# A gated convolution and attention block on eight cores: one VectorE operation per elu, and the attention's setup in parts

## Chip, cores and metric

The kernel runs on all 8 cores of one Trainium2 chip. The metric is the device time of the slowest core in microseconds; the time before is the median of 3 runs. The cores exchange nothing: core 2b + h computes channels 64h to 64h + 63 of the output of image b, and both cores of an image do most of the work ahead of that in full.

## The reference

`x` has 4 images of 64x64 tokens with 128 channels. Cut to what is computed:

```python
c1 = conv3x3(elu(x), W1) + b1
a, b = split(conv3x3(c1, W2) + b2)        # 128 + 128 channels
c3 = a * sigmoid(b)
q, k, v = c3 @ Wq + bq, c3 @ Wk + bk, c3 @ Wv + bv       # 4, 4 and 16 wide
e = exp(q @ k.T / 4 - rowmax) * strictly_causal
att = e @ v / (sum(e) + 1e-10)
t = x + c3 + tile(att, 8) @ W3 + b3       # eight heads with the same att
z = layernorm(t);  t = t + (z @ z.T) @ z
z = layernorm(t)
# 64 experts pick 8 tokens each by softmax over tokens, pool them,
# run a gelu MLP (128 -> 512 -> 128) and add the result back, weighted
```

Since the eight heads have the same input, `tile(att, 8) @ W3` is `att` times the sum of W3's eight blocks of 16 rows. `elu(x)` is x above zero and exp(x) - 1 below.

## The kernel before

The 4096 tokens of an image are cut into 8 groups (`GROUPS`) of 512 tokens, which are 8 rows of the image. Channels lie on the partitions. A convolution is done in a form with fewer products: pairs of pixels are turned into four "forms" (`make_forms`, lines 420, 422, 423), and each operand is split into a high part and the rest (`high_x` on ScalarE, line 1107; `low_x` on VectorE, line 1314; the same for c1 with lines 1125 and 1349, `high_c` and `low_c`), so that three products give nearly full precision. W1 and W2 are prepared in the same way at the start (`make_weights`, lines 427 to 431, on VectorE for W1 and GpSimd for W2; copies on ScalarE; low parts on VectorE, lines 1244 to 1252). All products of the convolutions are of line 718: `c1` for the first convolution, `c2b` and `c2a` for the two halves of the second. One run of 12 chunks makes a "sum" half and an "own" half in two PSUM banks. ScalarE copies the sum half (`copy_m`, line 1116), GpSimd adds and subtracts (`add_m`, lines 1718 and 1719), VectorE makes pixels of both halves (`pixels`, line 1331 for c1, line 1336 for c2b and c2a). `tanh` (ScalarE, line 1130), its scale (VectorE, line 1490) and `gate` (GpSimd, line 1730) make c3.

The elu of group g has two stages. `exp_x` on ScalarE waits for the load of x and writes exp(x) (line 1097). `elu` on VectorE takes min(., 1) - 1 (TENSOR_SCALAR, line 1300), waits for it, and then computes max(x, 0) plus that (SCALAR_TENSOR_TENSOR, line 1302). `forms_x` follows, on VectorE for groups 0 to 3 and on GpSimd for the others.

The attention of a group: `qkv` (TensorE line 773, ScalarE line 1137, VectorE lines 1359 and 1362), `v` (lines 781, 1369), scores of q and k whose row maxima VectorE takes (`max`, lines 791 and 1381), `negmax`, `fold` (TensorE line 868) and `foldq` (VectorE line 1408), which put the negated maximum into the operand; then scores again (line 813), exponentials (ScalarE line 1148) and values (line 843). `mix` (line 857) multiplies with the summed W3 in `w3s`. `gram` (line 876) turns the normalised tokens, and ScalarE's `turned` (line 1163) copies them to `zt`; the first 1024 columns of `zt` hold W3 until then.

The order of work is one list for all engines, made by `plan()`: `attention_steps()` gives the attention's order by hand, `conv_steps()` the convolutions', and `plan()` weaves the second into the first by `SLACK` so that each group's c3 is there when `qkv` is due. Each engine walks the list and does the stages that it has a function for; semaphores carry all dependencies. An engine does its own stages strictly in that order. `qkv(0)` comes after the first 9 of the 12 chunks of c1 of group 3, and ("ready",) stands just before it.

In ("ready",) VectorE waits for the small weights and does five operations: the last column of `w3s` (line 1285), the sum of W3's eight blocks (TENSOR_REDUCE, line 1286), a factor on `wqs` (line 1287) and two columns `hb` of scaled biases (lines 1288 and 1289), the last of which raises `s_set`. TensorE and ScalarE wait for `s_set` in their own ("ready",), ahead of `qkv(0)`. The placing of `tanh(0)` (three chunks after the end of c2b of group 0) and of `foldq(0)` (after the first maxima) matters for the change.

Of the kernel before, what the change touches and what calls it, by code (L numbers as in the profile page):

```python
# [28 lines left out]
ALU = mybir.AluOpType  # L29
# [111 lines left out]
def attention_steps():  # L141
# [5 lines left out]
    out += [("foldq", 0)]  # L147
# [46 lines left out]
def conv_steps():  # L194
# [12 lines left out]
    for n, (k, g, part) in enumerate(runs):  # L207
        def later(d, *steps):
            out[min(n + 1 + d, len(runs))] += steps
        if part == HALF - 1:  # L210
            later(COPY_LATER, ("copy_m", k, g), ("add_m", k, g))
        if part == CHUNKS - 1:
            later(PIX_LATER, *([("small",)] if (k, g) == ("c1", 0) else []), ("pixels", k, g))
            if k == "c1":
                later(FC_LATER, ("forms_c", g))
                later(HC_LATER if g != 1 else 8, ("high_c", g))
                later(1 + (HC_LATER if g != 1 else 8), ("low_c", g))
            if k == "c2b":
                later(TANH_LATER, ("tanh", g))
            if k == "c2a":  # L220
                later(GATE_LATER, ("gate", g))
# [50 lines left out]
def program(nc, x_cm, x_nat, w1, w2, wqkv, columns, w3, b3, gate_wt,  # L272
# [29 lines left out]
    with ctx:  # L302
# [147 lines left out]
        s_rows = semaphore("rows_zeroed")  # L450

# [4 lines left out]
        elu_min = signal("elu_min")  # L456
# [229 lines left out]
        def _(pe):  # L686
# [162 lines left out]
            def mix(g):  # L849


                pe.wait_ge(a_out.sem, a_out.at(g))
# [200 lines left out]
        def _(act):  # L1053
# [35 lines left out]
            def exp_x(g):  # L1089
# [7 lines left out]
                act.activation(elu_rows(g)[:, rows, 1:1 + IW], xi[:, g % 2, rows, :], ACT.Exp).then_inc(elu_exp.sem, 1)  # L1097
# [62 lines left out]
            def turned(g):  # L1160

                act.wait_ge(mmm.sem, mmm.at(midx[("zt", g)]))
# [70 lines left out]
        def _(dve):  # L1233
# [46 lines left out]
            def ready():  # L1280
# [4 lines left out]
                dve.tensor_copy(w3s[:, C:C + 1], con[:, K_DEN:K_DEN + 1])  # L1285
                dve.tensor_reduce(w3s[:, 0:C], zt[:, 0:HEADS * C].rearrange("p (h c) -> p c h", h=HEADS), AX.X, ALU.add)
# [3 lines left out]
                                         in1=con[:, K_LOW:K_LOW + 1], op0=ALU.mult, op1=ALU.mult).then_inc(s_set, 1)  # L1290
                dve.wait_ge(s_set, 1)
                dve.wait_ge(s_rows, 1)

            def elu(g):
# [5 lines left out]
                dve.tensor_scalar(e, e, 1.0, -1.0, ALU.min, ALU.add).then_inc(elu_min.sem, 1)  # L1300
                dve.wait_ge(elu_min.sem, elu_min.at(g))
                dve.scalar_tensor_tensor(out=e, in0=xi[:, g % 2, rows, :], scalar=0.0, in1=e, op0=ALU.max,
                                         op1=ALU.add).then_inc(elu_out.sem, 1)
# [183 lines left out]
            def gate_scale(g):  # L1487
# [5 lines left out]
                      "ready": ready, "forms_c": forms_c, "tanh": gate_scale, "elu": elu, "forms_x": forms_x,  # L1493
# [380 lines left out]
```

## Time and profile before

| | us |
|---|---|
| median of 3 runs | 400.93 (399.23 to 400.96) |
| the profiled execution | 400.35 |
| its span, slowest core (7) | 398.4 |
| spans of the eight cores | 393.0 to 398.4 |
| TensorE busy | 344.1 (86%) |
| VectorE busy | 270.5 (68%) |
| ScalarE busy | 161.2 (40%) |
| GpSimd busy | 131.1 (33%) |

The page averages over stages with different limits: convolution setup to about 45 us, convolutions with attention woven in to about 240 us, attention alone to about 318 us, then the second layer. The chain of work that ended last can be followed back to 240 us only, so for the stages that the change touches the timeline and the waits are what is to be read. In a timeline row the columns are start, duration, engine, line, operation, output and inputs, shape, count, and in brackets the idle time of that engine just before it and what ended it. PE is TensorE, DVE VectorE, ACT ScalarE, POOL GpSimd. PEclk is the granted clock as a share of 2.4 GHz.

### The profile page before, as it was taken

Reading aid. Unit: us, or ns where it says so; the run is one execution under the profiler, and the core shown is the slowest. Engines: PE = TensorE matmul, PEld = TensorE weight load, DVE = VectorE, ACT = ScalarE, POOL = GpSimd, SP = SyncE. Lnnn points to the kernel's source line nnn. Section 1 sums busy time; section 2 is a strip of 40 time slices with the busy share of each in tenths; the row PEclk is TensorE's granted clock in tenths of the full one; section 3 lists DMA queues with packets and bytes.
Section 4 is the critical chain, followed back from the end, with each engine's and each line's share of the span. In section 5 each row is a group of like instructions: output and inputs, shape, how many; then the busy total and the mean of one; then the engine's idle time right before and its main releaser. Section 6 shows DMA issues by size and latency. Waiting matters only on the chain. (4 is left out here: it accounts for less than half of the span.)

```text
span 398.4 us, 6378 instructions; the slowest of 8 cores (393.0 to 398.4 us)
## 1 busy us (share of the span) xinstructions
PE 344.1 (86%) x2364; PEld 254.1 (64%) x2364; DVE 270.5 (68%) x624; ACT 161.2 (40%) x273; POOL 131.1 (33%) x149
## 2 busy tenths in 40 slices
PE   4656798797899999997998998999988886698995
PEld 1556798797797887785876664655533685376322
DVE  4999956694776977756867968989831348673023
ACT  2443424241414433433434544556577327722001
POOL 5464476876673353330230121110210027400000
PEclk9668699998989999998999999999999999889998
DMA  7610100300000000000000006917900079619902
GB/s 181 181 41 2 34 33 2 86 0 0 2 2 0 29 0 28 0 2 27 2 1 28 0 2 174 317 63 221 331 3 2 3 213 321 239 52 322 338 30 107
DMA packets 8031, 34.03 MB, mean 85 GB/s; under 512 B 1344, under 2 KB 1984, under 8 KB 4800
## 3 DMA queue, kind: packets, MB, share of 16 engines
q1 hardware_dynamic: 8000, 33.62, 26.6%
q8 instruction: 19, 0.31, 0.3%
q14 instruction: 12, 0.10, 0.1%
HBM read 32.57 MB, written 1.05 MB: 84 GB/s over the span
## 5 line engine op out<-in xcount | busy, mean ns | idle before, releaser
L1381 DVE TENSOR_REDUCE mpart<-ps 128x1 f32<-128x512 f32 (+2 forms) x144 | 86.2, 637 | 24.8 <-PE ps L791 23.8
L1148 ACT ACTIVATE ex<-ps 128x512 f32<-128x512 f32 (+1 forms) x136 | 75.0, 586 | 69.2 <-PE ps L813 52.3
L718 PE MATMUL ps<-cp,w2s 128*128 128x256 f32 (+1 forms) x576 | 93.7, 301 | 3.8 <-issue 2.5
L718 PEld LDWEIGHTS ps<-cp,w2s 128*128 128x128 f32 x576 | 83.9, 202 | 11.0 <-issue 6.3
L813 PE MATMUL ps<-qm,kst 128*128 128x512 f32 (+2 forms) x144 | 52.9, 400 | 4.8 <-DVE kst L1362 2.6
L791 PE MATMUL ps<-kst,qst 128*128 128x512 f32 (+2 forms) x144 | 56.0, 408 | 0.7 <-DVE kst L1362 0.6
L718 PE MATMUL ps<-xp,w1s 128*128 128x256 f32 (+1 forms) x252 | 40.9, 315 | 7.7 <-DVE xp L1314 7.0
L718 PEld LDWEIGHTS ps<-xp,w1s 128*128 128x128 f32 x252 | 37.0, 213 | 12.7 <-issue 7.6
L843 PE MATMUL ps<-ex,vs 128*17 128x512 f32 (+2 forms) x288 | 38.4, 562 | 2.9 <-ACT ex L1148 2.9
L813 PEld LDWEIGHTS ps<-qm,kst 128*128 128x128 f32 x144 | 26.2, 190 | 19.3 <-ACT ex L1148 8.5
L791 PEld LDWEIGHTS ps<-kst,qst 128*128 128x128 f32 x144 | 27.1, 193 | 15.1 <-ACT ex L1148 7.7
L1743 POOL TENSOR_SCALAR rs<-mv 128x4 f32<-128x4 f32 x8 | 1.8, 227 | 96.0 <-issue 83.0
L1718 POOL TENSOR_TENSOR p<-p 128x256 f32<-128x256 f32 x24 | 19.9, 827 | 37.2 <-ACT p L1116 37.2
L1116 ACT ACTIVATE p<-ps 128x512 f32<-128x512 f32 x24 | 14.3, 595 | 42.8 <-PE ps L718 42.8
L1719 POOL TENSOR_TENSOR p<-p 128x256 f32<-128x256 f32 x24 | 20.2, 844 | 0.0
L1336 DVE SCALAR_TENSOR_TENSOR p<-ps,cols,p 128x512 f32<-128x512 f32 x16 | 12.0, 748 | 11.5 <-PE ps L718 4.2
L1730 POOL TENSOR_TENSOR c<-p 128x512 f32<-128x512 f32 x8 | 10.5, 1307 | 26.2 <-DVE p L1336 26.2
L420 POOL TENSOR_TENSOR z2t<-T 128x512 f32<-128x512 f32 x7 | 8.1, 1158 | 24.6 <-DVE T L1331 16.7
L843 PEld LDWEIGHTS ps<-ex,vs 128*17 128x17 f32 x288 | 5.0, 95 | 12.8 <-ACT ex L1148 7.7
L1416 DVE TENSOR_TENSOR xn<-ps,xn 128x512 f32<-128x512 f32 x8 | 5.5, 685 | 11.2 <-PE ps L868 11.1
L1314 DVE TENSOR_TENSOR xp<-zt,xp 128x1280 fp32r<-128x1280 f32 (+1 forms) x7 | 11.7, 1675 | 1.9 <-ACT xp L1107 1.9
L1178 ACT ACTIVATE z<-T,rs 128x128 f32<-128x128 f32 x25 | 10.5, 483 | 6.1 <-DVE rs L1537 6.1
(203 smaller groups left out, 564.7 us busy)
## 6 DMA issues: line engine op xcount, KB each, us to landing
wa<-in_f SPq DMA_DIRECT2D x11, 1024.0 KB, 13.7
late<-in_f SPq DMA_DIRECT2D x6, 1024.0 KB, 15.1
xn<-in_x_nat SPq DMA_DIRECT2D x8, 256.0 KB, 3.9
zt<-in_f SPq DMA_DIRECT2D x2, 1024.0 KB, 8.1
T<-in_f SPq DMA_DIRECT2D x2, 1024.0 KB, 7.6
z<-in_f SPq DMA_DIRECT2D x2, 1024.0 KB, 10.8
xi<-in_x_cm SPq DMA_DIRECT2D x6, 320.0 KB, 3.0
T<-in_w SPq DMA_DIRECT2D x1, 1152.0 KB, 10.5
```

The source lines that it names most:

```text
L718: mm = pe.matmul(acc[:, a, dst, :], w[:, wi, dy, form, lo:lo + C], x[:, xi_, src, form, :], start=(m == wi == xi_ == 0), stop=(m >= HALF - ...
L791: mm = pe.matmul(bank[:, 0:w], qst[:, g % 2, 128 * r:128 * r + 128], kst[:, GT * c:GT * c + w], start=True, stop=(c < g))
L813: mm = pe.matmul(bank[:, at:at + w], kst[:, 128 * i:128 * i + 128], qm[:, g % 2, q0:GT], start=(at == 0), stop=not diag, skip_group_check= ...
L843: mm = pe.matmul(pvbank[QUAD * q:QUAD * q + VW, q0:GT], vs[:, i, :], e[:, at:at + w], start=(i < 4 and not (g == 0 and i > 0)), stop=(i >= ...
L1116: act.activation(mc, conv_bank((k, g, "sum")), ACT.Copy).then_inc(m_copied.sem, 1)
L1148: act.activation(ex[:, n % ESL, 0:w], ring(("exp", g, u))[:, 0:w], ACT.Exp).then_inc(e_out.sem, 1)
L1178: ins = act.activation(z2[:, 128 * tile:128 * tile + 128], T[:, tile, :], ACT.Identity, bias=rs[:, n % LS, 2, r:r + 1], scale=rs[:, n % LS ...
L1314: dve.tensor_tensor(x_forms(g)[:, 1, rows, :, :], vx[:, rows, :, :], x_forms(g)[:, 0, rows, :, :].bitcast(F32), ALU.subtract).then_inc(x_l ...
L1336: ins = dve.scalar_tensor_tensor(out=(sg if k == "c2b" else ya).rearrange("p (n a) -> p a n", a=2), in0=own, scalar=cols[:, col:col + 1], ...
L1381: dve.tensor_reduce(mpart[:, g % 2, r, c:c + 1], ring(st)[:, 0:w], AX.X, ALU.max).then_inc(smax.sem, 1)
L1718: pool_e.tensor_tensor(ms[:, 0:GT // 2], mc[:, 0:GT // 2], mc[:, GT // 2:], ALU.add)
L1719: pool_e.tensor_tensor(ms[:, GT // 2:], mc[:, 0:GT // 2], mc[:, GT // 2:], ALU.subtract).then_inc(m_added.sem, 1)
```

## The change

`exp_x` on ScalarE now makes relu(-x), waits for it, and makes exp(-relu(-x)), which is exp(min(x, 0)). `elu` on VectorE is one operation: (that - 1), then the maximum with x. `ready` is split in three: `scales` (`wqs` and `hb`, raising `s_set`) just before `tanh(0)`, `ready` with its waits alone, and `w3` after `foldq(0)`, which raises a new semaphore `s_w3`; `mix` on TensorE and `turned` on ScalarE wait for it.

```diff
@@ attention_steps
     out += [("negmax", 0), ("fold", 0)]
-    out += [("foldq", 0)]
+    out += [("foldq", 0), ("w3",)]
@@ conv_steps
             if k == "c2b":
-                later(TANH_LATER, ("tanh", g))
+                later(TANH_LATER, *([("scales",)] if g == 0 else []), ("tanh", g))
@@ tensor, mix
+                pe.wait_ge(s_w3, 1)
                 pe.wait_ge(a_out.sem, a_out.at(g))
@@ scalar, exp_x
-                act.activation(elu_rows(g)[:, rows, 1:1 + IW], xi[:, g % 2, rows, :], ACT.Exp).then_inc(elu_exp.sem, 1)
+                e = elu_rows(g)[:, rows, 1:1 + IW]
+                act.activation(e, xi[:, g % 2, rows, :], ACT.Relu, scale=-1.0).then_inc(elu_neg.sem, 1)
+                act.wait_ge(elu_neg.sem, elu_neg.at(g))
+                act.activation(e, e, ACT.Exp, scale=-1.0).then_inc(elu_exp.sem, 1)
@@ scalar, turned
+                act.wait_ge(s_w3, 1)
                 act.wait_ge(mmm.sem, mmm.at(midx[("zt", g)]))
@@ vector
-            def ready():
+            def scales():
                 dve.wait_ge(s_b, N_B)
                 dve.wait_ge(s_con, 16)
-                dve.tensor_copy(w3s[:, C:C + 1], con[:, K_DEN:K_DEN + 1])
-                dve.tensor_reduce(w3s[:, 0:C], zt[:, 0:HEADS * C].rearrange("p (h c) -> p c h", h=HEADS), AX.X, ALU.add)
                 dve.tensor_scalar(wqs[:, 0:QUAD], wqs[:, 0:QUAD], 0.25, None, ALU.mult)
                 dve.tensor_tensor(hb[:, 1:2], cols[:, 3:4], con[:, K_SCALE:K_SCALE + 1], ALU.mult)
                 dve.scalar_tensor_tensor(out=hb[:, 0:1], in0=cols[:, 3:4], scalar=con[:, K_SCALE:K_SCALE + 1],
                                          in1=con[:, K_LOW:K_LOW + 1], op0=ALU.mult, op1=ALU.mult).then_inc(s_set, 1)
+            def ready():
                 dve.wait_ge(s_set, 1)
                 dve.wait_ge(s_rows, 1)
+            def w3_sum():
+                dve.tensor_copy(w3s[:, C:C + 1], con[:, K_DEN:K_DEN + 1])
+                dve.tensor_reduce(w3s[:, 0:C], zt[:, 0:HEADS * C].rearrange("p (h c) -> p c h", h=HEADS), AX.X,
+                                  ALU.add).then_inc(s_w3, 1)
@@ vector, elu
-                dve.tensor_scalar(e, e, 1.0, -1.0, ALU.min, ALU.add).then_inc(elu_min.sem, 1)
-                dve.wait_ge(elu_min.sem, elu_min.at(g))
-                dve.scalar_tensor_tensor(out=e, in0=xi[:, g % 2, rows, :], scalar=0.0, in1=e, op0=ALU.max,
-                                         op1=ALU.add).then_inc(elu_out.sem, 1)
+                dve.scalar_tensor_tensor(out=e, in0=e, scalar=-1.0, in1=xi[:, g % 2, rows, :], op0=ALU.add,
+                                         op1=ALU.max).then_inc(elu_out.sem, 1)
```

## Rows read from the trace of the kernel before

**Rows 1.** The view of the cores: span and mean granted clock of each.
```profile
core 5: 397.2 us, clock 0.963
...
core 7: 398.4 us, clock 0.946
```

**Rows 2.** Windows of core 7: window, length, busy us by engine, PEclk, DMA share, GB/s.
```profile
15.30:45.10 29.80, 19.47 (x108) 18.87 (x109) 29.52 (x28) 12.67 (x17) 19.16 (x15) 0.73 0.15 46
45.10:51.00 5.90, 5.89 (x28) 5.90 (x28) 4.69 (x8) 1.72 (x3) 1.00 (x2) 0.50 0.00 1
82.40:92.70 10.30, 7.93 (x63) 7.61 (x62) 10.21 (x16) 2.98 (x5) 10.25 (x10) 0.98 0.00 0
115.00:160.00 45.00, 44.39 (x327) 37.24 (x325) 32.95 (x80) 16.37 (x27) 20.00 (x24) 1.00 0.04 13
```

**Rows 3.** TensorE's timeline on core 7, places where it waited, 26 to 93 us.
```profile
26.56 6.52 PE L718 MATMUL ps<-cp,w1s 128*128 128x256 f32 x36 [4.36 <-DVE cp L1314]
...
45.11 11.57 PE L718 MATMUL ps<-cp,w2s 128*128 128x256 f32 x72 [2.48 <-issue]
...
61.03 1.12 PE L773 MATMUL ps<-c,wqs 128*128 128x512 f32 x2 [1.11 <-DVE hb L1289]
...
71.11 2.46 PE L718 MATMUL ps<-cp,w2s 128*128 128x256 f32 x18 [1.34 <-DVE p L1336]
...
92.79 0.48 PE L868 MATMUL ps<-con,dg 128*128 128x128 f32 x1 [2.46 <-DVE dg L1401]
```

**Rows 4.** Lines 1300 and 1097 of core 7: ns min/median/max; who ended VectorE's idle time.
```profile
L1300 DVE TENSOR_SCALAR T<-T x7: 480/494/1014, 9.1 to 108.7; 128x640 f32<-128x640 f32 x5, 128x576 f32<-128x576 f32 x2
...
  ACT T L1097: 1.6, 1
...
L1097 ACT ACTIVATE T<-xi x7: 672/722/757, 8.4 to 102.9; 128x640 f32<-128x640 f32 x5, 128x576 f32<-128x576 f32 x2
```

**Rows 5.** Timeline of core 7, setup of the convolutions, 8 to 27 us.
```profile
8.41 0.69 ACT L1097 ACTIVATE T<-xi 128x576 f32<-128x576 f32 x1 [1.73 <-DMA xi<-in_x_cm]
...
15.41 1.86 POOL L427 TENSOR_TENSOR ex<-T 128x768 f32<-128x768 f32 x1 [9.16 <-DMA zr<-in_masks]
15.62 2.32 DVE L1302 SCALAR_TENSOR_TENSOR p<-xi,p 128x640 f32<-128x640 f32 x1
...
21.22 0.57 ACT L1116 ACTIVATE p<-ps 128x512 f32<-128x512 f32 x1
...
22.30 1.01 DVE L423 TENSOR_TENSOR zt<-p 128x320 f32<-128x320 f32 x1
...
25.02 1.49 DVE L1314 TENSOR_TENSOR cp<-zt,cp 128x1280 fp32r<-128x1280 f32 x1
```

**Rows 6.** Timeline of core 7, the attention's setup, 56 to 61 us.
```profile
56.78 0.75 DVE L1336 SCALAR_TENSOR_TENSOR p<-ps,cols,p 128x512 f32<-128x512 f32 x1 [1.49 <-PE ps L718]
...
57.51 2.10 DVE L1286 TENSOR_REDUCE w3s<-zt 128x128 f32<-128x1024 f32 x1
57.67 1.31 POOL L1730 TENSOR_TENSOR c<-p 128x512 f32<-128x512 f32 x1 [1.00 <-DVE p L1336]
...
60.22 0.76 DVE L1289 SCALAR_TENSOR_TENSOR hb<-cols,con 128x1 f32<-128x1 f32 x1
```

**Rows 7.** TensorE's timeline on core 5, the same stages.
```profile
46.38 8.82 PE L718 MATMUL ps<-cp,w2s 128*128 128x256 f32 x72 [1.36 <-issue]
...
58.27 1.35 PE L718 MATMUL ps<-xp,w1s 128*128 128x256 f32 x9 [0.91 <-DVE p L1336]
...
61.24 1.22 PE L773 MATMUL ps<-c,wqs 128*128 128x512 f32 x1 [1.61 <-DVE hb L1289]
```

**Rows 8.** Timeline of core 7: VectorE after line 1408, ScalarE after the last elu.
```profile
100.96 0.69 DVE L1381 TENSOR_REDUCE mpart<-ps 128x1 f32<-128x512 f32 x1 [3.70 <-PE ps L791]
...
104.54 0.60 ACT L1116 ACTIVATE p<-ps 128x512 f32<-128x512 f32 x1 [0.94 <-PE ps L718]
```

**Rows 9.** ScalarE's groups by line: the first table load; the other is line 1226's.
```profile
L1057 ACT ACT_TABLE_LOAD x1 | 1.3, 1283 | 0.7 <-PEq L1859 0.7
```

More of the change, by code:

```diff
@@ L450, in program @@
         s_rows = semaphore("rows_zeroed")
+        s_w3 = semaphore("w3_summed")
         s_held = semaphore("held")
@@ L455, in program @@
         elu_exp = signal("elu_exp")
-        elu_min = signal("elu_min")
+        elu_neg = signal("elu_negative_part")
         elu_out = signal("elu_out")
@@ L1492, in _ @@
             stages = {"w1_own": w1_own, "w1_low": w1_low, "w2_low": w2_low, "small": small,
-                      "ready": ready, "forms_c": forms_c, "tanh": gate_scale, "elu": elu, "forms_x": forms_x,
+                      "scales": scales, "ready": ready, "w3": w3_sum, "forms_c": forms_c, "tanh": gate_scale, "elu": elu, "forms_x": forms_x,
                       "low_x": low_x, "low_c": low_c, "pixels": pixels, "stack": stack, "max": maxima,
```

## The prediction, made before the changed kernel was timed

> **What bounds the kernel now.** I read the view of the cores first, since the time is that of the slowest: core 7, 398.4 us, clock 0.946, then core 5, 397.2 us [rows 1]. The profiled run took 400.35 us, so 1.95 us lie around the span; it is 0.58 us under the median of 400.93. The sum below is made against 400.35.
>
> Then the windows of core 7, to see which engine is full where the change acts [rows 2]. From 15.3 to 45.1 us VectorE is busy 29.52 of 29.80 us and TensorE 19.47: this is the setup of the convolutions, and VectorE alone sets its pace. From 82.4 to 92.7 us VectorE is full again (10.21 of 10.30) while TensorE waits at the end. From 115 to 160 us TensorE is busy 44.39 of 45.00: what is gained ahead of it is carried through, since nothing there waits for a fixed time; loads are issued on events of the same chain. The last view is TensorE's timeline, filtered to the places where it waited for VectorE [rows 3]: 4.36 us before the second group's c1, 1.11 before the first projection (line 773, for `hb` of line 1289), 1.34 and 2.46 later. A part of the change is worth something only if it shortens one of these waits.
>
> **The elu.** It runs eight times. Removed from VectorE: line 1300, a TENSOR_SCALAR of 0.48 to 1.01 us, median 0.494. Added to ScalarE: one more ACTIVATE of the size of line 1097, 0.722 us in the median, 0.672 for the first group [rows 4], with a wait between the two ACTIVATEs, which I put at 0.05 us, an estimate from such waits in these rows (line 1097 ends at 9.10, line 1300 begins at 9.1). The remaining VectorE operation has the same shape and operands in SBUF as line 1302: same price.
>
> Why line 1300 varies: VectorE and GpSimd hold each other up. At 15.62 us VectorE begins line 1302 (solo 0.83 us) while GpSimd runs line 427 from 15.41 to 17.27; it ends only at 17.94, 0.67 us after GpSimd's does [rows 5]. So the two take turns, each for a whole operation: an operation that is removed is not simply worth its duration, as the engine may stand in the same turn anyway. The Trainium skill, SBUF — State Buffer, "Who interferes with whom", states this as a lock: a VectorE operation in a two-port mode, or with two SBUF inputs, excludes GpSimd's for its whole length. By it TENSOR_REDUCE is exempt, which the trace bears out: beside the w3 reduction GpSimd's line 1730 took 1.31 us, its mean elsewhere [rows 6].
>
> Replaying the turns, with solo times from rows where the other engine was idle:
> - First group: VectorE waited for line 1097, which began when its DMA landed at 8.41 [rows 5]. The chain loses 0.48 + 0.03 and gains 0.67 + 0.05: c1 of group 0 starts 0.2 us later.
> - Groups 1 and 2, 15 to 26.5 us: VectorE loses two operations, 0.5 and 1.0 us. But ScalarE, in order, does the third elu's two ACTIVATEs (DMA landed at 18.48) ahead of W2's copies and `copy_m`: line 1116 moves from 21.22 to about 22.05. That delays GpSimd's `add_m`, which leaves VectorE's line 423 free of it (done at 22.65, not 23.31), but puts `add_m` beside line 1314. My replay has line 1314 end 0.4 to 1.1 us before its 26.51, and the next step, line 1331, which needs `add_m`, only 0.3 to 0.4 earlier than it was. Where the loads land so that ScalarE is already nearly the last, the same replay gives 0.2 us more. I take 0.3 us gained; bounds from 0.2 lost to 0.7 gained.
> - Group 3, 38 us: what follows is `low_c(1)`, which waits for GpSimd's forms and ScalarE's `high_c`, not for elu; gain 0.1 at most, taken as 0.
> - Group 4, 48.5 us: VectorE idles after it; 0.
> - Group 5, 66.9 us: GpSimd's forms and `add_m` take turns with lines 1300 and 1302, and the pixels behind them end TensorE's 1.34 us wait [rows 3]. One turn of 0.35 us goes: 0.3 gained, bounds 0 and 0.4.
> - Group 6, 85.6 us: VectorE is full up to TensorE's wait of 2.46 [rows 2, 3]. Line 1300 goes, but the pixels wait for `add_m` as well: 0.2 gained, bounds 0 and 0.6.
> - Group 7, 108.7 us: core 7's TensorE does not wait behind it, other cores' 0.85 us; 0, bound 0.4.
> ScalarE's extra 0.77 us lies elsewhere in its idle time (the tightest is the last elu, with 0.94 us free ahead of `copy_m` [rows 8]); without that cover it would cost up to 0.77 each time.
>
> **The attention's setup.** At 57.5 us VectorE does five operations on the path: the w3 column, the reduction of 2.10 us, and three small ones, of which lines 1288 and 1289 take 0.7 each for a single column because GpSimd's `add_m` runs beside them. TensorE stands still for 1.11 us at the end of it [rows 3, 6]; on core 5 for 1.61, after 0.91 for the pixels [rows 7]. All of it leaves this place, so core 7 gets 1.11 us. What is late next: `c3` of group 0, written by GpSimd's line 1730, at 57.67 + 1.31 = 58.98, before TensorE's 59.92; so on core 7 the whole wait goes.
> The three scales move ahead of line 1490, where VectorE has 1.49 us idle before the pixels at 56.78 [rows 6]. Queued behind them are `tanh`'s scale, those pixels, and through them the gate and the last third of c1. They cost 0.17 + 0.1 + 0.1 us alone and about 1.5 if each loses a turn to GpSimd, as here; on core 7 that just fits. On core 5 TensorE already waits for the pixels [rows 7], and I get them 0.36 us later, leaving 1.2 of 1.6. Value 1.1 gained; bounds 0.8 and 1.6.
> The w3 reduction, 2.10 + 0.14 us, comes after line 1408. There VectorE waits 3.70 us for TensorE's next scores [rows 8]: 0. If the cover were gone it would delay maxima that are not due for tens of steps. TensorE's new wait in `mix` and ScalarE's in `turned` come more than 10 us after it: 0.
>
> **Sum.** 0.3 + 0.3 + 0.2 + 1.1 = 1.9 us: 400.35 - 1.9 = 398.4. With every bound on the good side 0.7 + 0.4 + 0.6 + 0.4 + 1.6 = 3.7: 396.6; on the bad side 0.8 - 0.2 = 0.6: 399.7.
>
> **Rivals.**
> A. The clock decides. From 45.1 to 51.0 us core 7's TensorE had a granted clock of 0.50, the lower level of 1.2 GHz [rows 2], after 2.48 us without work: 72 products took 11.57 us against core 5's 8.82 at full clock [rows 3, 7], 2.75 us dearer. Every shift moves where such stretches fall. If the slowest core gets one more of that size, 398.4 + 2.75 = 401.2, which is slower; it decides once a new low stretch costs over 1.9 us. If instead one goes, which is as likely since waits get shorter, 395.7. Against both: 8 cores had different stretches and span only 393.0 to 398.4.
> B. The elu is bound by its latency, not by VectorE's time. Then each of eight pays 0.77 - 0.52 = 0.25 us, 2.0 in all, and with 1.1 from the setup: 400.35 + 2.0 - 1.1 = 401.2, slower. It decides from the point where VectorE waits for line 1097 in more than four or five of the eight. The rows show one such wait [rows 4]. This is where the Trainium skill, ScalarE: Activation LUTs, "Rules for kernel authors", would point: relu and its like belong on VectorE, not ScalarE. Per operation the rows agree, 0.494 against 0.722 us.
> C. The ScalarE delay eats the elu's gain: nothing but the setup's 0.8 to 1.1, and 0.2 lost at the start: about 399.5, no change.
> D. The relu doesn't share the loaded table, and each exponential pays a load of 1.28 us and one back [rows 9]: three elus in the setup alone 7.7, about 406. One load now serves Copy, Exp, Tanh and Identity. The Trainium skill's ScalarE: Activation LUTs, "Table sets: the hidden batching unit", says relu is in every set.
>
> **How the numbers follow.** Forecast 0.57; A slower 0.06, A faster 0.10; B 0.05; C 0.20; D 0.02. A measurement here tells about 0.5% from no change, 2.0 us. The forecast of 398.4 is 2.5 us under the median but 1.95 under the profiled run, and its own range 396.6 to 399.7 straddles the bound; I give it 0.42 faster and 0.15 same. With A's good half 0.52 faster; same 0.15, C 0.20 and half of A's bad side and B, 0.41; slower 0.07. The range leaves out D and the outer part of A: 396.0 to 401.2.
>
> **What would show it.** In the profile after: TensorE's wait before the first projection (line 773 now) gone on core 7 and its start near 59.6 us; line 1116 at 22.0; one VectorE operation per elu of 0.8 us or more; the small scales near 54 us; c2b of group 0 starting 0.3 us earlier; the w3 reduction at about 95 us with idle time behind it. It is wrong if c2b of group 0 begins later, if the projection waits for `c3` or the pixels instead, or if low clock stretches differ on the slowest core.

## The result, and the profile after

The changed kernel takes 397.17 us in the median, where the kernel before takes 400.15 us in the runs beside it; the ratio is 0.9886, with a 95% interval of 0.9849 to 0.9923. The medians are of all five runs, while ratios in this text leave out runs in which one die ran disturbed, here two (401.26 and 425.88 us). So it is faster by 1.14%, some 4.6 us, and beyond the half per cent that can be told from no change. The profiled run took 394.83 us. My forecast was 1.95 us less than the profiled run before: direction and range held the result, the gain forecast is less than half of the measured one.

From the page of the changed kernel, its first lines:

```profile
span 393.1 us, 6386 instructions; the slowest of 8 cores (389.2 to 393.1 us)
PE 340.4 (87%) x2364; PEld 250.9 (64%) x2364; DVE 265.6 (68%) x616; ACT 166.6 (42%) x281; POOL 132.4 (34%) x149
```

Eight operations have left VectorE (624 to 616) and eight have come to ScalarE (273 to 281). The view of the cores, beside [rows 1]:

```profile
core 5: 390.0 us, clock 0.975
...
core 7: 393.1 us, clock 0.961
```

Core 7 is still the slowest, 5.3 us shorter. Its windows over the stretches of [rows 2], shifted with the work (window, length, busy us by engine, PEclk, DMA share, GB/s):

```profile
15.90:45.20 29.30, 21.10 (x113) 20.51 (x114) 28.28 (x26) 14.76 (x20) 19.38 (x15) 0.72 0.15 46
45.20:51.10 5.90, 5.90 (x39) 5.90 (x38) 3.98 (x7) 1.74 (x3) 2.90 (x3) 0.71 0.19 52
...
115.00:160.00 45.00, 44.41 (x325) 37.07 (x323) 34.44 (x86) 18.57 (x30) 17.06 (x23) 1.00 0.04 13
```

VectorE is still nearly full in the setup of the convolutions, 28.28 of 29.30 us. Behind c2b's start the granted clock is 0.71 where it was 0.50. TensorE's timeline on core 7, the places of [rows 3]:

```profile
26.23 3.15 PE L719 MATMUL ps<-cp,w1s 128*128 128x256 f32 x13 [3.04 <-DVE cp L1326]
...
44.54 10.25 PE L719 MATMUL ps<-cp,w2s 128*128 128x256 f32 x72 [2.41 <-issue]
...
57.88 1.02 PE L774 MATMUL ps<-c,wqs 128*128 128x512 f32 x2
...
67.60 2.46 PE L719 MATMUL ps<-cp,w2s 128*128 128x256 f32 x18 [1.14 <-DVE p L1348]
...
89.05 0.66 PE L870 MATMUL ps<-con,dg 128*128 128x128 f32 x4 [2.36 <-DVE dg L1413]
```

The wait of 1.11 us ahead of the projection is gone; the second group's wait is 3.04 us for 4.36, the next 1.14 for 1.34, fold(0)'s 2.36 for 2.46. From c1 of group 0 (15.33 us before, 15.93 after) fold(0) comes after 73.1 us where it came after 77.5. The groups of core 7 by line (ns min/median/max), beside [rows 4]:

```profile
L1100 ACT ACTIVATE T<-xi x7: 674/722/739, 8.8 to 99.3; 128x640 f32<-128x640 f32 x5, 128x576 f32<-128x576 f32 x2
...
L1102 ACT ACTIVATE T<-T x7: 683/739/742, 9.6 to 100.0; 128x640 f32<-128x640 f32 x5, 128x576 f32<-128x576 f32 x2
...
L1314 DVE SCALAR_TENSOR_TENSOR T<-T,xi x7: 758/821/1351, 10.3 to 105.1; 128x640 f32<-128x640 f32 x5, 128x576 f32<-128x576 f32 x2
```

The timeline of core 7 over the setup of the convolutions and at the new place of W3's sum, beside [rows 5, 8]:

```profile
8.84 0.68 ACT L1100 ACTIVATE T<-xi 128x576 f32<-128x576 f32 x1 [3.52 <-DMA xi<-in_x_cm]
...
21.70 0.57 ACT L1121 ACTIVATE p<-ps 128x512 f32<-128x512 f32 x1
...
22.57 0.98 POOL L1730 TENSOR_TENSOR p<-p 128x256 f32<-128x256 f32 x1
22.89 1.35 DVE L1314 SCALAR_TENSOR_TENSOR T<-T,xi 128x640 f32<-128x640 f32 x1
...
23.52 1.31 POOL L1731 TENSOR_TENSOR p<-p 128x256 f32<-128x256 f32 x1
...
24.30 1.87 DVE L1326 TENSOR_TENSOR cp<-zt,cp 128x1280 fp32r<-128x1280 f32 x1
...
92.39 1.94 DVE L1305 TENSOR_REDUCE w3s<-zt 128x128 f32<-128x1024 f32 x1
97.35 0.69 DVE L1393 TENSOR_REDUCE mpart<-ps 128x1 f32<-128x512 f32 x1 [3.02 <-PE ps L792]
```

The relu takes 0.722 us in the median, as priced. The heads of W3 are summed at 92.39 us with 3.02 us of idle time behind, so this move is covered.

**Where the time went, over all cores.** One core mixes the change with its own clock, so I also cut every core's trace at TensorE's first products of c1, c2 and the projection of group 0, at fold(0), at fold(1), and at the last group's projection. The worked-out lengths in us, each column from one execution of the kernel:

| stretch | before, full clock | after, full clock | mean of 8 cores, before | after |
|---|---|---|---|---|
| c1 of group 0 from the first ScalarE operation | 6.90 | 7.09 | 6.91 | 7.09 |
| c1 of group 0 to c1 of group 1 | 11.22 | 10.30 | 11.41 | 10.97 |
| third c1 to c2 of group 0 | 8.57 | 8.32 | 8.57 | 8.32 |
| c2 of group 0 to its projection | 14.85 | 12.99 | 15.05 | 13.23 |
| projection to fold(0) | 31.76 | 31.25 | 32.11 | 31.24 |
| fold(0) to fold(1) | 21.38 (scales_only) | 21.31 | 23.13 | 22.08 |
| fold(1) to the last projection | 124.9 | 124.9 | 124.81 | 124.68 |

("Full clock" is the commonest value among cores without a low stretch in that place; before had no such core between the folds. In the row from c1 of group 0 to c1 of group 1 nearly every core has a low stretch, and the lengths scatter, 11.15 to 12.37 and 10.29 to 12.27 us, so there the mean is the better measure: 0.44 us.) From c1 of group 0 to the last linear layers (the first product of `gram`'s result with `zt`) the mean went from 308.25 to 303.64 us: 4.6 us, less 0.19 at the start. The columns at full clock give 0.92 + 0.25 + 1.86 + 0.51 + 0.07 = 3.6; with 0.44 for the first term it is 3.1. What is left is in the lengths from the projection on, where cores differ by low stretches of the clock.

### The profile page after: what moved, and what is told of

It reads as the page before. It is cut to its first block and busy times, and to the rows that moved or that the text cites. A ratio compares the mean times of both kernels' runs of the same rounds, so it can differ in the third digit from the quotient of the medians.

```text
span 393.1 us, 6386 instructions; the slowest of 8 cores (389.2 to 393.1 us)
## 1 busy us (share of the span) xinstructions
PE 340.4 (87%) x2364; PEld 250.9 (64%) x2364; DVE 265.6 (68%) x616; ACT 166.6 (42%) x281; POOL 132.4 (34%) x149
## 5 line engine op out<-in xcount | busy, mean ns | idle before, releaser
L719 PE MATMUL ps<-cp,w2s 128*128 128x256 f32 (+1 forms) x576 | 89.8, 293 | 3.6 <-issue 2.4
L719 PEld LDWEIGHTS ps<-cp,w2s 128*128 128x128 f32 x576 | 79.9, 193 | 10.4 <-issue 6.2
L792 PE MATMUL ps<-kst,qst 128*128 128x512 f32 (+2 forms) x144 | 55.1, 402 | 0.7 <-DVE kst L1374 0.6
L719 PE MATMUL ps<-xp,w1s 128*128 128x256 f32 (+1 forms) x252 | 42.3, 322 | 9.2 <-DVE xp L1326 8.5
L719 PEld LDWEIGHTS ps<-xp,w1s 128*128 128x128 f32 x252 | 38.4, 221 | 14.2 <-issue 9.8
L1439 DVE TENSOR_SCALAR rd<-ps 128x2 f32<-128x2 f32 x16 | 2.5, 154 | 15.4 <-PE ps L859 15.4
```

The source lines that it names most:

```text
L719: mm = pe.matmul(acc[:, a, dst, :], w[:, wi, dy, form, lo:lo + C], x[:, xi_, src, form, :], start=(m == wi == xi_ == 0), stop=(m >= HALF - ...
L792: mm = pe.matmul(bank[:, 0:w], qst[:, g % 2, 128 * r:128 * r + 128], kst[:, GT * c:GT * c + w], start=True, stop=(c < g))
```

## The experiments

**The halves, alone.** elu_only takes the change of `exp_x` and `elu` and nothing of the setup; setup_only the reverse. They ran twice: at first on a chip where the part behind the start of the last linear layers took 72 to 83 us by core (72 to 75 in the traces of the kernels before and after), so that the comparison of whole times told nothing there, then on another.

```diff
 elu_only: before.py with
+  act.activation(e, xi[:, g % 2, rows, :], ACT.Relu, scale=-1.0)
+  act.activation(e, e, ACT.Exp, scale=-1.0)
+  dve.scalar_tensor_tensor(out=e, in0=e, scalar=-1.0, in1=xi[:, g % 2, rows, :], op0=ALU.add, op1=ALU.max)
 setup_only: before.py with
+  later(TANH_LATER, *([("scales",)] if g == 0 else []), ("tanh", g))
+  out += [("foldq", 0), ("w3",)]
```

> The kernel before with the new elu alone (relu and exponential on ScalarE, one VectorE operation). Stage theory: in the profile from the first c1 to the second 0.4 us shorter in the mean of the cores, from the third c1 to c2b of group 0 0.25 shorter, c2b of group 0 to the first projection 0.4 to 0.5 shorter although the setup stands where it was, the projection to the first fold 0.5 shorter: 1.6 us in all, less 0.2 at the start, time 398.5 to 399. Rival, ScalarE eats it: under 0.5 us in all, 400. Clock theory: the waits change as above but the time moves by more than their sum, since low clock stretches fall elsewhere.

> The kernel before with the setup in parts alone (scales before the first tanh, w3 after the first fold), elu as before. Stage theory: TensorE's wait before the first projection falls from 1.5 to 1.6 us to about 0.2, then for c3 of GpSimd's line instead of hb; all other stages as before; 1.1 to 1.5 us, time 398.6 to 399. If the scales cost turns against GpSimd, the pixels before come up to 0.4 us later and 1.1 remains. Clock theory: cores lose the low stretch that two cores had right after this wait, and the time falls by over 2 us.

> The elu's change alone, as in the earlier kernel of that name, to time it against the kernel before on another chip, beside the setup alone. By the stretches of the traces the elu is worth 3.5 us up to the last linear layers' start (308.25 to 304.74) and the setup 1.5: a ratio of 0.991 to 0.992. The rival, by which the elu was worth 0.8 us and the rest is the clock's chance: 0.997 to 0.998.

> The moved setup alone, as in the earlier kernel of that name. By the stretches it gives 1.35 us between c2 and the projection at full clock, and gives part back where the old elu of group 7 lets GpSimd's bias operation start first: a ratio of 0.996 to 0.998. The rival, that the setup carries most of the changed kernel's gain: 0.992 or less.

On the first chip the ratios were 1.0011 (0.9961 to 1.0062) and 1.0016 (0.9958 to 1.0075). On the second: elu 0.9922 (0.9894 to 0.9949), setup 0.9951 (0.9924 to 0.9979). The two gains add up to 1.27%, the change as a whole gave 1.14%: they are additive within their intervals. The setup gave a little more than the 0.2 to 0.4% that I had expected, and its interval covers nearly all of that. The stretches agree in all four traces: between c2 and the projection of group 0, 14.85 us before, 14.33 with the elu alone, 13.5 with the setup alone, 12.99 with both. So the setup is worth 1.35 us there and the elu 0.5. Up to the last linear layers the mean falls from 308.25 to 304.74 and 304.72 us in the two traces of the elu alone, less 0.19 at the start, and to 306.79 and 305.87 in those of the setup alone. By these lengths the elu is the larger half; the intervals of the whole times overlap and don't show it. The 1.6 us that I expected of elu_only by stages was about half of that: I had nothing behind fold(0), where it won over 1 us (147.94 to 146.60 and 146.81 up to the last projection).

**The setup, taken apart.** w3_late_only leaves the small scales where they were and only sums W3's heads later. scales_only moves the scales and leaves the sum at its old place, behind what the projection waits for.

```diff
 w3_late_only: setup_only with
-  later(TANH_LATER, *([("scales",)] if g == 0 else []), ("tanh", g))
+  later(TANH_LATER, ("tanh", g))
-  out.append(("ready",))
+  out += [("scales",), ("ready",)]
 scales_only: setup_only with
-  out += [("foldq", 0), ("w3",)]
+  out += [("foldq", 0)]
-  out.append(("ready",))
+  out += [("ready",), ("w3",)]
```

> As setup_only, but the three small scales stay where they were, just before the first projection; only the reduction of w3 is moved. If the reduction's 2.1 us was the cost, the wait before the projection goes to about 0.2 as in setup_only. If VectorE and GpSimd take turns, the small ones now begin beside GpSimd's gate (1.31 us) and add_m and each waits out a whole operation there: the wait stays at 0.5 us or more, and half of the gain or less is left.

> The kernel before, with the small scales moved ahead of the gate's setup and the sum of W3's heads made right behind it, so that the projection waits for neither; where the sum stands, VectorE is as busy as before. My theory of this stage: what the projection gets back is the wait for the 2.10 us reduction, wherever that reduction stands as long as it isn't ahead of it. Then the stretch from c2 to the projection of group 0 is 13.5 us at full clock, as in the kernel with the whole setup moved, and its wait is 0.2 us, ended by GpSimd's gate. The rival: VectorE's 2.1 us behind the setup hold up the pixels or the gate of what comes next, so that the stretch from the projection to the fold grows from 31.76 to 32.5 us or more on a core at full clock.

w3_late_only took 404.2 us in the median on the first chip, ratio 0.9851 with too wide an interval to use (0.9673 to 1.0029). Its stretch from c2 to the projection is 13.45 us in the mean, as with the whole setup moved. The timeline of its core 3:

```profile
57.38 0.17 DVE L1289 TENSOR_SCALAR wqs<-wqs 128x32 f32<-128x32 f32 x1
57.47 0.15 DVE L1290 TENSOR_TENSOR hb<-cols,con 128x1 f32<-128x1 f32 x1
...
57.54 0.21 DVE L1291 SCALAR_TENSOR_TENSOR hb<-cols,con 128x1 f32<-128x1 f32 x1
...
59.06 1.10 PE L775 MATMUL ps<-c,wqs 128*128 128x512 f32 x2 [0.19 <-POOL c L1742]
```

With no reduction ahead of them the scales fall in a pause of GpSimd and take 0.53 us, not the 0.24 + 0.74 + 0.21 us that they took behind it on the same kind of core before (core 6). scales_only has the stretch at 13.41 to 13.70 us on seven cores (14.68 on one, at clock 0.78), and the next stretch did not grow (31.50 to 31.61 us, where its rival wanted 32.5); 398.29 us in its profiled run. Either move alone is worth the whole 1.35 us, and the two do not add up. The rival of w3_late_only, that the small scales then cost 0.5 us or more of wait, fell: the wait is 0.2 us. In all of these the projection waits 0.2 us at most, for `c3` of GpSimd's gate: what I had named as late next. The theory that TensorE's wait is the reduction's 2.10 us, less what GpSimd's gate needs anyway, stands.

**The relu's price.** elu_no_relu has one operation on each engine: it leaves the relu out, so values above zero come out as exp(x) - 1.

```diff
 elu_no_relu: before.py with
-  dve.tensor_scalar(e, e, 1.0, -1.0, ALU.min, ALU.add)
-  dve.scalar_tensor_tensor(out=e, in0=xi[:, g % 2, rows, :], scalar=0.0, in1=e, op0=ALU.max, op1=ALU.add)
+  dve.scalar_tensor_tensor(out=e, in0=e, scalar=-1.0, in1=xi[:, g % 2, rows, :], op0=ALU.add, op1=ALU.max)
```

> The kernel before with ScalarE's single exponential and the one new VectorE operation; the part left out is the cut at zero, so values above zero come out as exp(x) - 1. Its time against elu_only is what ScalarE's relu costs. If ScalarE's second operation holds up the setup (line of the sums' copy 0.8 us later), the first c1 begins 0.2 us earlier and the second 0.4 to 1 us earlier relative to the first; if it is hidden but for the start, elu_only and this differ by 0.2 us.

From the first ScalarE operation to c1 of group 0 it takes 6.37 us on all cores, against 7.09 with the relu and 6.90 before: the relu costs 0.72 there, the removed operation gave 0.53, together the 0.2 that the prediction had; the 0.2 us that I expected between this kernel and elu_only was wrong, since it lacks the relu but still has the single VectorE operation. From there to the last linear layers it takes 305.10 us in the mean, elu_only 304.74: the other seven relus cost nothing. The whole times on that chip, 404.75 us and 0.998 (0.9909 to 1.005), tell nothing.

**Again, with old elus in single groups.** after_again is the changed kernel once more; the others bring the old elu back in the groups of their names.

```diff
+  if g not in (3, 4, 7):      # after_old_elu_347; g > 0 in _0, g < 7 in _7, g != 4 in _4
     (the new elu)
+  else:
+    (the old elu)
```

> The changed kernel once more, beside the next ones on one chip. Stages as in its first profile: 8.3 us from the third c1 to c2b of group 0, 13.0 from there to the first projection at full clock and 13.3 to 13.6 with a low clock stretch, 31.25 to the first fold, then to the second 21.3 at full clock and 22.8 with one low stretch. Against the kernel before 0.98 to 0.99.

> The changed kernel with the old elu for groups 3, 4 and 7, which the prediction had put at nothing. If each is worth what the stages say, the third c1 to c2b of group 0 goes back from 8.3 to 8.57 us (group 3), from there to the first projection from 13.0 to 13.5 (group 4), and the first to the second fold at full clock from 21.3 to 22.4 (group 7), while with a low stretch there it stays 22.8, as TensorE is then the bound. The projection to the first fold stays at 31.25 (groups 5 and 6 are new). If the prediction was right for them, none of the three stages moves.

> The changed kernel with the old elu for group 0 alone, whose chain waits for a DMA and then for ScalarE. If that group is bound by latency, line 1314's first execution comes 0.2 us earlier after the DMA's landing (1.24 us from the start of the first exponential instead of 1.43), and the first product of c1 0.2 us earlier; the later stages are as in the changed kernel, and the time gains 0.2 us at most.

> The changed kernel with the elu of group 7 alone as before (one exponential on ScalarE, two operations on VectorE); the first seven are the new ones. The race theory: this one operation of 0.5 us sets whether VectorE's last small operation ahead of fold(1) starts before or after GpSimd's bias operation, so on some cores (3 of 8 in the kernel with groups 3, 4 and 7 old) TensorE waits 1.97 us instead of 0.82, and the stretch from fold(0) to fold(1) is 22.45 or 23.95 us there; every stretch ahead of it is that of the changed kernel (18.3, 13.0 and 31.25 us at full clock). Time 0.3 to 0.5% over the changed kernel, ratio to the kernel before 0.992. The rival, that groups 3 and 4 lose the race: no wait over 0.85 us, and the ratio stays 0.988.

> The changed kernel with the elu of group 4 alone as before. In my prediction this one was free, since VectorE idles after it. If the half us that the elu alone gave between c2 and the projection of group 0 comes from group 4, the stretch is 13.45 to 13.5 us at full clock here, as with the setup alone, against 13.0 in the changed kernel; the stretch from c1 of group 2 to c2 of group 0 stays 8.32, and no core waits over 0.85 us at fold(1). If it is free, the stretch stays 13.0.

after_again: 395.57 us, ratio 0.9883 (0.9853 to 0.9914), so the result repeats. after_old_elu_0: 394.69 us in one run; c1 starts 6.90 us after ScalarE's first operation in place of 7.09. after_old_elu_347: 396.98 us in one run, and 305.59 us from c1 to the linear layers against 303.29. There the third c1 to c2 is back at 8.57 us, c2 to the projection at 13.50 to 13.68 on seven cores, and the projection to fold(0) stays at 31.25: groups 3 and 4, which I had put at nothing, are worth what the stages say.

**Group 4** is where I had written 0. With its elu old the stretch from c2 to the projection is 13.51 to 13.53 us on the cores at full clock, against 12.99: half a us, 394.07 us in one run. The kernel before shows why on any core but the one that I read. Its core 6:

```profile
49.89 1.29 POOL L420 TENSOR_TENSOR zt<-T 128x640 f32<-128x640 f32 x1 [0.81 <-issue]
...
55.13 0.75 DVE L1336 SCALAR_TENSOR_TENSOR p<-ps,cols,p 128x512 f32<-128x512 f32 x1 [2.00 <-POOL p L1719]
```

and core 6 of the changed kernel, whose c2 starts 0.23 us later:

```profile
49.59 1.28 POOL L420 TENSOR_TENSOR zt<-T 128x640 f32<-128x640 f32 x1
...
54.92 0.75 DVE L1348 SCALAR_TENSOR_TENSOR p<-ps,cols,p 128x512 f32<-128x512 f32 x1 [1.32 <-POOL p L1731]
...
55.72 1.35 PE L719 MATMUL ps<-xp,w1s 128*128 128x256 f32 x9 [0.59 <-DVE p L1348]
...
57.27 1.10 PE L774 MATMUL ps<-c,wqs 128*128 128x512 f32 x2 [0.20 <-POOL c L1742]
```

VectorE did idle after the elu, 2.00 us, as I had read. But that idle time ends with GpSimd's `add_m`, and GpSimd's queue begins with line 420, which copies that very elu. It starts 5.32 us after c2 where it started at 5.85, every operation behind it moves with it, then the pixels, then `c3`. On core 7 the low clock had made TensorE the releaser of the same pixels [rows 6], and it hid this chain.

**Group 7: a race of a few hundredths.** Here too I had written 0. In the kernels with the old elu some cores waited 1.97 us ahead of fold(1) and others 0.85. The timeline of core 5 of after_old_elu_7:

```profile
109.13 0.72 POOL L1741 TENSOR_TENSOR p<-p 128x256 f32<-128x256 f32 x1
...
109.73 0.17 DVE L1422 COPY dg<-nmh 128x4 f32<-128x4 f32 x1
109.81 0.16 DVE L1423 TENSOR_TENSOR dg<-nm,nmh 128x4 f32<-128x4 f32 x1
109.81 1.29 POOL L1757 TENSOR_TENSOR xn<-xn,b3s 128x512 f32<-128x512 f32 x1
...
110.03 0.65 PE L871 MATMUL ps<-con,dg 128*128 128x128 f32 x4 [0.85 <-DVE dg L1423]
```

Core 4 of the same run:

```profile
108.92 1.26 POOL L1757 TENSOR_TENSOR xn<-xn,b3s 128x512 f32<-128x512 f32 x1
108.94 1.26 DVE L1423 TENSOR_TENSOR dg<-nm,nmh 128x4 f32<-128x4 f32 x1
...
110.26 0.65 PE L871 MATMUL ps<-con,dg 128*128 128x128 f32 x4 [1.97 <-DVE dg L1423]
```

Where GpSimd's bias operation starts 0.02 us ahead (0.01 to 0.05 on the cores of this kind), VectorE's operation on four columns lasts until it is done, 1.26 us in place of 0.16, and TensorE waits 1.12 us more. With the old elu of group 7 and nothing that forces the order, 42 cores of seven traces show this wait and 20 of them lost the race: 1 of 5 in the kernel before, 6 of 6 and 3 of 7 in the two of the setup alone, 3 of 4, 1 of 6 and 3 of 6 in w3_late_only, scales_only and after_old_elu_347, 3 of 8 here. With the new elu none of 55 did, though the bias follows only 0.01 to 0.02 us behind there too. Why the order holds then, from core 7 of the changed kernel:

```profile
111.01 0.72 POOL L1731 TENSOR_TENSOR p<-p 128x256 f32<-128x256 f32 x1
111.08 0.67 DVE L1412 COPY dg<-nmh 128x4 f32<-128x4 f32 x1
111.67 0.15 DVE L1413 TENSOR_TENSOR dg<-nm,nmh 128x4 f32<-128x4 f32 x1
111.69 1.27 POOL L1747 TENSOR_TENSOR xn<-xn,b3s 128x512 f32<-128x512 f32 x1
```

VectorE comes some 0.53 us earlier against `add_m` (its copy starts 0.07 us behind the second half's start, for 0.60 on core 5 above), stands beside that half, and both of its small operations start in the gap when that ends, ahead of the bias. after_old_elu_7 loses it on 3 of 8 cores as expected, but its ratio is 0.9878 (0.9833 to 0.9924), not the 0.992 that I expected: one of the three that lost is the slowest core of its profiled run, at 392.2 us, but the cores differ by more than 1.1 us in other ways, and the time of the slowest doesn't show it. The mean from fold(0) to the last projection agrees: 147.2 us, for 146.8 in both traces of the changed kernel, as three losses of 1.1 us in eight cores would give.

setup_bias_waits forces the order in the setup's kernel:

```diff
 setup_only, GpSimd's bias:
+  pool_e.wait_ge(dg_out.sem, dg_out.at(g))
   pool_e.tensor_tensor(xn...
```

> The kernel before with the moved setup alone, and one wait more: GpSimd's bias operation ahead of fold(1), 1.28 us long, starts only when VectorE's last small operation of the fold (128x4) is done. The race theory: in the kernels with the old elu a few hundredths of a us decide which of the two starts first, and where GpSimd does, VectorE's operation lasts 1.25 us in place of 0.16 and TensorE waits 1.97 us in place of 0.85. Then no core of this run shows a wait of over 1.1 us ahead of fold(1) (it was 6 of 8 cores with the moved setup alone), and the stretch from fold(0) to the first fold of the next product falls from a mean of 23.2 to 22.3 us or less. The rival, that the long wait comes from VectorE being late with the operations ahead of that one: the wait of 1.97 us stays on several cores.

Its core 6:

```profile
112.19 0.16 DVE L1413 TENSOR_TENSOR dg<-nm,nmh 128x4 f32<-128x4 f32 x1
...
112.41 0.65 PE L871 MATMUL ps<-con,dg 128*128 128x128 f32 x4 [0.85 <-DVE dg L1413]
112.50 1.27 POOL L1748 TENSOR_TENSOR xn<-xn,b3s 128x512 f32<-128x512 f32 x1 [0.26 <-DVE dg L1413]
```

No core shows a wait over 0.89 us, so the race theory holds and VectorE was not late by itself. In the lengths the forced order isn't seen: from fold(0) to fold(1) the mean is 22.97 us, not 22.3 as I had expected, and 23.22 and 22.76 in the two traces of the setup alone; from fold(0) to the last projection it is 147.58 against 148.43 and 147.41 there. 397.66 us in one run. So the wait is shown to come from the order, and what a forced order is worth is not shown.

**The clock.** Between fold(0) and the last projection stretches at the lower level lie mostly in three places: right behind fold(0), some 15 us behind it, and some 69 us behind fold(1). Over all 18 traces a core needs 146.2 us with one in the first or in the third place alone (46 cores), 147.7 with both (35), 146.5 with the second and third (17) and 145.1 with the second alone (11); the other 35 have three, or lost the race. So the first and the third cost 1.5 us each and the second 0.3 to 0.4. There is a fourth place, right behind fold(1): all 20 cores that lost the race, where TensorE waited 1.97 us, have a low stretch there, and none of the 124 others.

Counting cores under 147 us: 0 of 8 in the kernel before, 8 of 48 in the six traces with all elus old, 37 of 56 in the seven with the new elu of group 7 and no filling (5 or 6 of 8 in each). Of the 40 slower cores with old elus 14 had lost the race and 24 had low stretches in both expensive places; with the new elu none lost it and 19 of 56 had both. In the mean over these 48 and 56 cores the length falls from 147.83 to 146.74 us. That the first place is low on fewer cores (32 of 56, for 26 of the 34 that kept the race) goes with a wait of 2.36 us for 2.46; that it comes of it is not shown. To see what the waits do, products on zeros were put into the two long ones, ahead of c2b of group 0 and of fold(0); the last kernel also brings back group 0's old elu.

```diff
+  pe.wait_ge(s_con, 16)
+  stay_warm(WARM_C2)       # 16 in after_filled, 9 in the two others
   pe.wait_ge(s_lo, 4)
...
+  if g == 0:
+      stay_warm(WARM_FOLD) # the same
   pe.wait_ge(dg_out.sem, dg_out.at(g))
```

> The changed kernel with 16 products of 128x128 that nobody reads, in TensorE's waits before c2b of group 0 (2.2 to 3.7 us long) and before the first fold (2.36 us). Clock theory: what is left of the difference between cores in these stages is the low clock after the waits; with the waits filled all eight show 13.0 us to the first projection and 21.3 between the folds, and the slowest core gains 1.5 to 2 us. If the low clock has another cause, stages stay mixed (13.4, 22.8) and the time is that of the changed kernel. If the filling runs at the low clock itself (3.8 us), the stages grow by up to 1.5 us.

> The changed kernel with nine products on zeros put into each of the two long waits of TensorE (ahead of c2b of group 0 and of fold(0)). Sixteen of them took 3.73 us of records per pair of waits and overshot each wait by about 1.1 us; nine should take 2.1 us, inside waits of 2.23 and 2.36 us, so c1 to c2 stays at 18.3 to 18.4 us and the stretch up to the fold at 31.25. If the granted clock is lost to the waits, the low stretches behind both go away: the stretch from c2 to the projection is 12.1 to 13.0 us on every core, and the fold's following stretches sum to 146.1 in place of 146.8, together 0.7 to 1 us less than the changed kernel, a ratio to the kernel before of 0.986. The rival: the products are too few to keep the clock, or the low stretch only moves to the next wait, and the ratio stays at 0.988.

> As the last, and group 0's elu as before the change: ScalarE's exponential alone, then two operations of VectorE. At the start nothing of GpSimd's lies beside VectorE, so the extra operation of ScalarE in the first elu is bare: I priced it at 0.2 us, and the start of c1 should come 0.2 us earlier than in the kernel with nine products alone. Ratio to the kernel before 0.985 if both hold; the rival is that the start is set by another wait and both kernels give the same time.

Sixteen products overshoot: each wait's end came 1.1 us later (third c1 to c2 9.4 us for 8.32, projection to fold 32.3 for 31.25). The 12.15 us to the projection for 12.99 are no gain of the clock: the projection waits 0.2 us for `c3` in either kernel, and from the third c1 it comes after 21.56 us for 21.32. What was won from fold(0) on, 146.1 us for 146.8, was spent on the delays: 396.84 us, ratio 0.9907 (0.9872 to 0.9942), no better than without. Nine fit. The window of core 2 of after_filled_9 behind c2's start:

```profile
42.30:48.30 6.00, 6.00 (x51) 6.00 (x52) 5.34 (x8) 2.36 (x4) 2.93 (x3) 1.00 0.04 5
```

TensorE's timeline on the same core, the fill ahead of fold(0):

```profile
84.01 2.17 PE L705 MATMUL ps<-con 128*128 128x128 f32 x18
86.53 0.66 PE L875 MATMUL ps<-con,dg 128*128 128x128 f32 x4 [0.36 <-DVE dg L1418]
```

The granted clock is 1.00 behind c2's start, the wait for `dg` is 0.36 us for 2.36, and 31.25 us to the fold and 12.99 to the projection are kept; on one core, and on three of the last kernel, c2 starts 0.3 to 0.7 us later, and the projection 0.16 at most. That is one core, and after_again has 1.00 behind c2's start on seven of eight cores without any filling. Over all traces the difference shows: right behind the two filled waits none of the 24 cores of the three filled kernels has a low stretch, where without filling 14 of 56 with the new elu have one behind c2's start and 32 of 56 behind fold(0). Part of the low clock moved, as the rival had it: 18 of the 24 have one in the cheap place 15 us behind fold(0), where it was 7 of 56. All 24 are under 147 us from fold(0) to the last projection, mean 145.9 with nine. The expected 0.7 to 1 us is there in the stretches (302.30 us from c1 to the linear layers for 303.29 and 303.64). The whole times don't show it: of eight runs each only 393.75 and 393.45 us of after_filled_9 and 392.58 of the last can be compared, against 400.0 for the kernel before beside them, 0.984 and 0.981 without an interval, and the other thirteen took 396.64 to 412.23 us. The last kernel's c1 starts at 6.90 us as before, 0.2 us earlier than its sibling's. By the stretches they are the best versions; the time says so on three runs only, and whether the added products have a part in the long times of the other thirteen stays open (eight of the eleven runs of the kernel before beside them took 398.46 to 400.54 us).

## Why the prediction was right and where it was wrong

Right, by its own steps:

- **The start**, 0.2 us later: 6.90 to 7.09 us as the commonest value in every trace; the two terms were 0.72 and 0.53.
- **What is late next** at the projection, `c3` by GpSimd's gate: it ends the wait in every kernel without the reduction, 0.2 us. **W3's sum** behind `foldq(0)` cost nothing.
- **Groups 5 and 6**, 0.3 + 0.2 = 0.5: the stretch from projection to fold fell from 31.76 to 31.25. No run took the two apart.
- **Groups 1 and 2, and the start, 0.3 gained, net**, in size: 0.56 in the mean from c1 of group 0 to c1 of group 1 (11.23 us over 48 cores of six kernels, 10.67 over 56 of seven), less 0.19 at the start, makes 0.37. The way there was not as I had it, see below.
- **The relu elsewhere** is covered and its table is loaded: rivals B and D fell. elu_no_relu has only the start's 0.72 us over elu_only, and the trace after has two table loads, like the one before. Per operation the move costs, 0.722 us on ScalarE for 0.494 on VectorE, but VectorE's operation also took turns with GpSimd's, and the move won 0.78% (0.9922). The Trainium skill, ScalarE: Activation LUTs, "Rules for kernel authors", would keep a relu on VectorE: the rows agree with it per operation, and the time of this kernel doesn't. The Trainium skill, ScalarE: Activation LUTs, "Table sets: the hidden batching unit", has relu in every table set, and the two loads agree.

Wrong, by its own steps:

- **"Group 4: VectorE idles after it; 0."** This step failed by its mechanism. The idle time was a wait for GpSimd, whose queue starts with the copy of the elu. It is worth 0.52 us (12.99 against 13.51 with this one elu old). I read it on core 7, where a low clock put another releaser there.
- **"Group 7: 0, bound 0.4"** failed too. It shifts VectorE by some 0.53 us and so decides a race worth 1.12 us, lost on half the cores that showed the wait, though on one of the eight in the kernel before.
- **Groups 1 and 2: the path.** My replay had line 1314 (1326 now) end 0.4 to 1.1 us earlier, and it does: 26.17 us for 26.51, though ScalarE began 0.43 us later, so 0.77. But `copy_m` did not come 0.83 us later: it starts 12.86 us behind ScalarE's first operation, for 12.81 before, since the load of the third elu's x had landed earlier against it (9.36 us for 10.07). `add_m` does stand beside line 1326 as I had it, which lasts 1.87 us for 1.49. What failed is the step behind it, that the pixels then wait for `add_m` and come "only 0.3 to 0.4 earlier": it is done at 24.83 us, and the pixels start at 26.10 behind VectorE's own line 1326, 0.75 earlier against ScalarE's start. That this core has 11.23 to 10.30 us up to c1 of group 1 and the mean of the changed kernel's cores only 10.97 is scatter that I didn't take apart.
- **Group 3, "0.1 at most, taken as 0"**: 0.25 us, from 8.57 to 8.32, and back to 8.57 with its old elu in after_old_elu_347.
- **The setup, 1.1 us**: 1.35, inside the bounds. The term in it that failed is the pixels' delay of 0.36 us on cores like core 5. The small scales did lose their turns on the changed kernel (0.70 and 0.70 us on core 7), yet the pixels wait for GpSimd, so VectorE's idle time covers them (1.32 us of it are left on core 6, 0.63 on core 7): with the scales moved as well the stretch is 13.51 us, and 13.45 with W3's sum alone moved.
- **The clock** I had as rival A, with nearly even chances for both signs. The traces show a sign: fewer low stretches, in part through the race. At full clock and with the mean for groups 1 and 2 the steps sum to 0.56 - 0.19 + 0.25 + 0.52 + 1.35 + 0.51 + 0.07 = 3.1 us; the remaining 1.5 of 4.6 I put down to the race and the low stretches, as a remainder and not as a measured term. The larger part of it, 1.1 us, lies between fold(0) and the last projection and is there over all 48 and 56 cores as well (147.83 to 146.74); 14 losses in 48 at 1.1 us are some 0.3 of that. Against my sum of 1.9, 1.2 is missing in the steps and 1.5 in these.

Rival C, the setup alone, is out: the elu by itself gave 0.78%. The range, 396.0 to 401.2, held the median of 397.17 near its low end, since I had kept the bounds' good sides and A's good half in it. That was luck as well: the two quickest of the five runs, 394.83 and 395.25 us, and the median of after_again, 395.57, lie below it.

## What to carry to other kernels

Idle time behind a removed operation isn't slack until one knows what ends it: follow the releaser's own queue back, and see whether it starts with the removed operation's output. Do that on several cores, and on one at full clock, since a low stretch changes the releasers on the slowest core. Where VectorE and GpSimd hold each other up, price a removed operation by the order in which the pair's next operations start, and look for small operations that stand within some hundredths of a us of a long one; one wait in the right place fixes the order, and only the time can say whether that was worth it. Judge a low clock by many cores of several traces: behind one and the same wait some cores show it and some don't.

## What the runs showed of the hardware

- An operation on 128x4 values lasts 0.16 us if it starts with or ahead of GpSimd's of 1.28 us, and 1.26 if it starts 0.01 to 0.05 us behind it, on cores of one run.
- The low clock behind a wait: all 20 cores on which TensorE waited 1.97 us ahead of fold(1) have a low stretch right behind it, and none of the 124 on which it waited 0.89 us or less.
- Products on zeros in a wait, 2.17 us of records in one of 2.36: behind the two filled waits no core of 24 was granted the lower level, where 14 and 32 of 56 were without. A low stretch 15 us further on, worth 0.3 to 0.4 us, came on 18 of 24 for 7 of 56.
